# A memset on GpSimd behind each scatter of an edge-sorting graph kernel

## The chip, the core and the metric

The kernel runs on one core of a Trainium2 chip. The metric is the device time of one execution in microseconds (us); the median of several runs counts. The engines are TensorE (PE, with its weight loads PEld), VectorE (DVE), ScalarE (ACT), GpSimd (POOL) and SyncE (SP); each has its own instruction stream, and they wait for one another by semaphores.

## What is computed

3750 nodes with 256 features, 60000 edges, and four layers, each with a norm ahead of it and added to the nodes:

```python
x = x + _L0_gnn_ref(_layernorm(x), conv_weights, attn_l, attn_r, h_bias, src, dst, edge_type_8)  # 8 relations, 4 heads
x = x + _L0_ffn_ref(_layernorm(x)[None], ...)[0]      # shared MLP + top 2 of 4 experts, all four computed
x = x + _L1_gnn_ref(_layernorm(x), edge_attr_20, ...) # messages by source node, summed, then an MLP
x = x + _L1_ffn_ref(_layernorm(x)[None], ...)[0]      # top 2 of 16 experts
```

The first graph layer projects every node for each of eight relations, takes for each edge the projected rows of its source and destination, makes a softmax over the edges of a destination, and sums. The second graph layer needs the edges sorted by the other end.

## The kernel before

**Tiles and stages.** The nodes are 30 tiles of 128. The kernel is a row of stages; each ends with a barrier of all engines. The first stages load the edges, give each edge its place in an order by destination and in one by source, and make a record of it (4 numbers for the first table, 24 for the second). The records lie in SBUF as 128 rows by 469 columns and are written to the two tables in memory by scatters: one indirect DMA of GpSimd for each column, 128 records with 128 addresses.

**Who scatters when.** The class `Sender` (lines 279 to 302) issues a given number of columns on GpSimd, as a side program of another stage, in batches of 8. It uses two semaphores in turn, each scatter adds 16 to its batch's, and before a batch it waits for the batch before the last. At its end it waits for all. Nothing else in these stages runs on GpSimd, but for two operations ahead of it in the mixture. Its columns:

- table 0 (469): 20 while the order by source is ranked, 44 in the first norm, 405 in the projection;
- table 1 (255 of 469): 12 where the attention's result is joined, 26 in the second norm, 24 in the router of the mixture, 167 in the mixture, 26 in the third norm. The other 214 are sent by the attention itself, at line 817, between its gathers.

**The projection** (`project`, line 606). For each of 30 tiles TensorE makes eight relations, two matmuls each, and a small ninth product (line 714). It tells ScalarE and VectorE of each by an increment: eight of `mm` and one of `er_done` a tile. ScalarE moves five of the eight from PSUM (line 683), VectorE three (line 663) and the ninth (line 665), and SyncE stores the tile (line 642). TensorE waits for banks that come free. The counts in these waits are worked out in registers, as the tiles run in a loop.

**The norms** (`layer_norm`, line 305). VectorE reads the statistics of 30 tiles (line 332), normalises a tile (line 354), TensorE turns it and ScalarE keeps it.

**The router** (`route`, line 1072) has 60 small matmuls of TensorE and then a row of VectorE's operations. **The mixture** (`mixture`, line 1136) has ten groups of three tiles. In each TensorE gives 20 increments: 6 of the first layer, 5 of the second, 9 of the third. GpSimd adds a bias to all nodes (line 1189) before it begins to scatter.

**After them** come the attention (line 729, behind the projection), the second graph layer (its first GpSimd instruction is line 1415), and the last expert layer. The change doesn't touch these.

Of the kernel before, what the change touches and what calls it, by code (L numbers as in the profile page):

```python
# [14 lines left out]
P = 128  # L15
# [29 lines left out]
class Stage:  # L45
# [3 lines left out]
    def __init__(self, nc, name):  # L49
        self.nc, self.name, self.ctx, self.sems, self.open = nc, name, ExitStack(), [], None  # L50
# [28 lines left out]
class Chain:  # L79
# [5 lines left out]
    def __call__(self, ins):  # L85
        self.n += 1
        ins.then_inc(self.sem, 1)
        self.eng.wait_ge(self.sem, self.n)
# [27 lines left out]
def wait_positive(eng, sem, n):  # L116

    if not isinstance(n, int) or n > 0:
        eng.wait_ge(sem, n)
# [159 lines left out]
class Sender:  # L279


    BATCH = 8

    def __init__(self, nc, s, table, recs, addrs, first, columns):
        self.nc, self.table, self.recs, self.addrs = nc, table, recs, addrs
        self.first, self.columns = first, columns
        self.sent = [s.sem(f"sent{u}") for u in range(2)]

    def __call__(self, pool):
        batches = [range(i, min(i + self.BATCH, self.columns)) for i in range(0, self.columns, self.BATCH)]  # L290
        done = [0, 0]
        for n, batch in enumerate(batches):
            u = n % 2
            wait_positive(pool, self.sent[u], done[u])
            for i in batch:
                j = self.first + i
                self.nc.gpsimd.indirect_dma_start(  # L297
                    out=self.table, out_offset=bass.IndirectOffsetOnAxis(ap=self.addrs[:, j:j + 1], axis=0),
                    in_=self.recs[:, j, :], in_offset=None).then_inc(self.sent[u], 16)
            done[u] += 16 * len(batch)  # L300
        for u in range(2):
            wait_positive(pool, self.sent[u], done[u])
# [1740 lines left out]
```

## Time and profile before

| what | us |
|---|---|
| median of 3 runs | 4831.45 (4814.64 to 4866.49) |
| the profiled execution | 4803.32 |
| its span, first to last instruction | 4801.3 |
| GpSimd busy | 2252.0 (47%) |
| TensorE busy | 3068.2 (64%) |
| VectorE busy | 2066.0 (43%) |
| ScalarE busy | 1403.1 (29%) |

No engine is busy throughout, so the shares are means over stages with different limits. Read a stage by its timeline: what each engine did, how long it sat idle before it, and what by the profile ended that idle time ("remote" and "issue" are ends for which the profile shows no instruction of another engine). The span of an indirect DMA on GpSimd is the time GpSimd spends on it, not the transfer.

### The profile page before, as it was taken

How to read it: one execution, taken by the hardware profiler on the slowest of the kernel's cores; microseconds unless marked ns; L12 is line 12 of the kernel's file. 1: busy time of each engine (PE TensorE's matmuls, PEld its weight loads, DVE VectorE, ACT ScalarE, POOL GpSimd, SP SyncE). 2: the span in 40 equal slices, each digit the busy share in tenths (PEclk: the TensorE clock that was granted, in tenths of full speed). 3: DMA queues.
4: the chain of work that ended last, by engine and by line, in shares of the span. 5: the costliest groups of instructions: out<-in, count | busy, mean ns of one | idle time of the engine just before them, and what ended most of it. 6: DMA issues, size and time to landing. Idle time of an engine off the chain costs nothing. (4 is left out here: it accounts for less than half of the span.)

```text
span 4801.3 us, 65932 instructions
## 1 busy us (share of the span) xinstructions
PE 3068.2 (64%) x16144; PEld 2108.2 (44%) x16145; DVE 2066.0 (43%) x4938; ACT 1403.1 (29%) x3908; POOL 2252.0 (47%) x2199
## 2 busy tenths in 40 slices
PE   4201117776667777676662524759999998659997
PEld 1200106633333343333331413437777776348886
DVE  8200001255455565455555201358777775441110
ACT  0100002254445555454442101223332332302221
POOL 3677770144455555455454672145555553003443
PEclk7555558867777777777776656969999998769998
DMA  4100002311122222222240100032222222025664
GB/s 133 53 11 11 19 10 98 133 52 47 46 53 51 53 58 56 45 53 53 46 55 6 20 10 4 1 125 82 77 77 77 79 77 47 11 81 148 168 167 104
DMA packets 199075, 299.58 MB, mean 62 GB/s; under 512 B 58555, under 2 KB 144611, under 8 KB 198180
## 3 DMA queue, kind: packets, MB, share of 16 engines
q0 software_dynamic: 96448, 170.07, 16.2%
q1 hardware_dynamic: 102564, 128.84, 8.1%
q8 instruction: 19, 0.31, 0.0%
q14 instruction: 44, 0.36, 0.0%
HBM read 231.27 MB, written 71.26 MB: 63 GB/s over the span
## 5 line engine op out<-in xcount | busy, mean ns | idle before, releaser
L812 POOL DMA_INDIRECT att_got<-feat,att_rowidx x588 | 587.4, 999 | 928.3 <-ACT att_f L917 496.2
L1422 POOL DMA_INDIRECT conv_got<-xtab,conv_rowidx x500 | 482.1, 964 | 370.2 <-DVE conv_msg L1529 234.8
L297 POOL DMA_INDIRECT table<-l0a_rec,l0a_addr x469 | 474.5, 1012 | 236.0 <-issue 154.6
L709 PE MATMUL proj_ps<-proj_w,proj_xs 128*128 128x260 f32 x960 | 239.5, 410 | 504.9 <-issue 387.3
L1025 PE MATMUL att_pmax<-all_identb,att_away 128*128 128x512 bf16 x588 | 284.0, 483 | 365.7 <-ACT att_eT L961 229.6
L1474 PE MATMUL conv_pf<-conv_wf,conv_act 128*128 128x256 f32 x2000 | 466.0, 387 | 0.0
L976 PE MATMUL att_psum<-att_f,att_onehot 128*128 128x260 f32 x1176 | 435.5, 507 | 19.6 <-ACT att_f L917 16.1
L709 PEld LDWEIGHTS proj_ps<-proj_w,proj_xs 128*128 128x128 f32 x960 | 192.6, 204 | 541.5 <-issue 390.0
L1474 PEld LDWEIGHTS conv_pf<-conv_wf,conv_act 128*128 128x128 f32 x2000 | 390.1, 195 | 69.8 <-issue 1.9
L297 POOL DMA_INDIRECT table<-recs_rec,recs_addr x255 | 268.8, 1054 | 307.7 <-POOLq L61 194.5
L885 DVE TENSOR_REDUCE att_tmax<-att_pmax 128x4 f32<-128x2048 f32 x147 | 336.9, 2292 | 124.4 <-PE att_pmax L1027 94.4
L1440 ACT ACTIVATE conv_act<-conv_p,conv_bf 128x512 f32<-128x512 f32 x250 | 158.5, 684 | 577.5 <-PE conv_p L1466 548.5
L917 ACT ACTIVATE att_f<-att_got,att_ex 128x64 f32<-128x64 f32 x1176 | 311.0, 337 | 3.0 <-issue 1.4
L1907 PE MATMUL moe_p<-moe_xT,moe_w 128*128 128x128 f32 x2368 | 285.4, 279 | 32.7 <-DMA moe_w<-in_L_ffn_w 16.1
L663 DVE COPY proj_out<-proj_ps 128x260 f32<-128x260 f32 x90 | 38.4, 429 | 613.9 <-remote 370.6
L1025 PEld LDWEIGHTS att_pmax<-all_identb,att_away 128*128 128x128 bf16 x588 | 59.1, 100 | 545.6 <-issue 285.8
L1907 PEld LDWEIGHTS moe_p<-moe_xT,moe_w 128*128 128x128 f32 x2368 | 275.6, 195 | 40.1 <-issue 28.0
L976 PEld LDWEIGHTS att_psum<-att_f,att_onehot 128*128 128x128 f32 x1176 | 265.7, 250 | 62.3 <-ACT att_f L917 20.1
L1027 PE MATMUL att_pmax<-att_eT,att_select 32*128 32x512 bf16 x588 | 282.4, 480 | 0.0
L906 DVE TENSOR_TENSOR att_below<-att_e,att_terms 128x16 f32<-128x16 f32 x147 | 25.2, 171 | 538.0 <-remote 419.0
L1514 DVE TENSOR_TENSOR l2b_agg<-l2b_agg,conv_psum 128x256 f32 x500 | 210.6, 421 | 96.2 <-issue 55.5
L817 POOL DMA_INDIRECT table<-recs_rec,recs_addr x214 | 214.8, 1004 | 65.2 <-issue 65.2
(351 smaller groups left out, 5199.1 us busy)
## 6 DMA issues: line engine op xcount, KB each, us to landing
moe_w<-in_L_ffn_w SPq DMA_DIRECT2D x96, 512.0 KB
feat<-proj_out SPq DMA_DIRECT2D x30, 1040.0 KB
att_got<-feat,att_rowidx POOLq DMA_INDIRECT x588
conv_got<-xtab,conv_rowidx POOLq DMA_INDIRECT x500
xtab<-ln_row SPq DMA_DIRECT2D x60, 128.0 KB
table<-l0a_rec,l0a_addr POOLq DMA_INDIRECT x469
table<-recs_rec,recs_addr POOLq DMA_INDIRECT x469
table<-l0a_empty SPq DMA_DIRECT2D x25, 240.0 KB
```

Source lines behind the costliest of these rows:

```text
L297: self.nc.gpsimd.indirect_dma_start(out=self.table, out_offset=bass.IndirectOffsetOnAxis(ap=self.addrs[:, j:j + 1], axis=0), in_=self.recs ...
L709: ins = nc.tensor.matmul(ps[r % 7][:, 0:FW], xs[u][:, k, :], w[:, k, r, :], start=(k == 0), stop=(k == 1))
L812: nc.gpsimd.indirect_dma_start(out=got[u][:, k, :], out_offset=None, in_=feat, in_offset=bass.IndirectOffsetOnAxis(ap=rowidx[:, g * K + k: ...
L817: nc.gpsimd.indirect_dma_start(out=table1, out_offset=bass.IndirectOffsetOnAxis(ap=addr1[:, i:i + 1], axis=0), in_=rec1[:, i, :], in_offse ...
L885: v.tensor_reduce(tmax[:, :], pmax[:, :, :, :].rearrange("p k h e -> p h k e"), AX.XY, ALU.max).then_inc(tmax_ready, 1)
L917: nc.scalar.activation(f[(u - 3) % 2][:, k, h, 0:HD], got[s3][:, k, h * HD:(h + 1) * HD], ACT.Copy, scale=ex[:, k, h:h + 1]).then_inc(last ...
L976: ins = nc.tensor.matmul(psum[:, 0:HEADS * H1], oh[s3][:, k, :], flat(f[(u - 3) % 2][:, k, :, :]), start=(k == 0), stop=(k == K - 1))
L1025: nc.tensor.matmul(pmax[:, k, :, :], away[s1][:, k, :], bcast(c["identb"][:, :], [[0, HEADS], [1, P]]), start=True, stop=False)
L1027: ins = nc.tensor.matmul(pmax[:, k, :, :], select[:, k:k + 1].broadcast_to([ROWS, P]), eT[(u - 1) % 2][:, :, :], start=False, stop=True)
L1422: nc.gpsimd.indirect_dma_start(out=got[g % 3][:, k, :], out_offset=None, in_=xtab, in_offset=bass.IndirectOffsetOnAxis(ap=rowidx[:, g * K ...
L1474: ins = nc.tensor.matmul(pf[b][:, k, :], act1[s3][:, h, (2 * b + k) * P:(2 * b + k + 1) * P], wf2[:, h, :], start=(h == 0), stop=(h == 1))
L1907: ins = nc.tensor.matmul(ps[w][:, j * P:(j + 1) * P], wt[w][:, k, j * P:(j + 1) * P], xT[w][:, k, :], start=(k == 0), stop=(k == 1))
```

## The change

`Sender` gets a tile of 128x128 f32 and a semaphore of its own. Behind each scatter GpSimd waits for the memset behind the scatter before, and does a memset of the tile. The tile is read by nobody. All users of `Sender` change with it: 724 scatters. The attention's own scatters (line 817) stay as they are.

```diff
 class Sender:
     BATCH = 8
     def __init__(self, nc, s, table, recs, addrs, first, columns):
         self.nc, self.table, self.recs, self.addrs = nc, table, recs, addrs
         self.first, self.columns = first, columns
         self.sent = [s.sem(f"sent{u}") for u in range(2)]
+        self.pause, self.paused = s.sb("pause", [P, 128]), s.sem("paused")

     def __call__(self, pool):
         batches = [range(i, min(i + self.BATCH, self.columns)) for i in range(0, self.columns, self.BATCH)]
-        done = [0, 0]
+        done, pauses = [0, 0], 0
         for n, batch in enumerate(batches):
             u = n % 2
             wait_positive(pool, self.sent[u], done[u])
...
                 self.nc.gpsimd.indirect_dma_start(
                     out=self.table, out_offset=bass.IndirectOffsetOnAxis(ap=self.addrs[:, j:j + 1], axis=0),
                     in_=self.recs[:, j, :], in_offset=None).then_inc(self.sent[u], 16)
+                wait_positive(pool, self.paused, pauses)
+                self.nc.gpsimd.memset(self.pause[:, :], 0.0).then_inc(self.paused, 1)
+                pauses += 1
             done[u] += 16 * len(batch)
```

## Rows read from the trace of the kernel before

**Rows 1.** the page, busy tenths of TensorE in 40 slices of 120 us

```profile
PE   4201117776667777676662524759999998659997
```

**Rows 2.** the page's groups: operation, count | busy, mean ns | idle before

```profile
L297 POOL DMA_INDIRECT table<-l0a_rec,l0a_addr x469 | 474.5, 1012 | 236.0 <-issue 154.6
L297 POOL DMA_INDIRECT table<-recs_rec,recs_addr x255 | 268.8, 1054 | 307.7 <-POOLq L61 194.5
```

**Rows 3.** timeline of GpSimd, projection: start, duration, operation [idle before <-releaser]

```profile
177.56 0.97 POOL L297 DMA_INDIRECT table<-l0a_rec,l0a_addr  x1 [18.54 <-POOLq L61]
...
722.03 0.97 POOL L297 DMA_INDIRECT table<-l0a_rec,l0a_addr  x1 [0.30 <-issue]
```

**Rows 4.** timeline of three engines, one tile of the projection

```profile
276.02 8.73 PE L709 MATMUL proj_ps<-proj_w,proj_xs 128*128 128x260 f32 x28 [42.81 <-issue]
...
298.63 0.39 ACT L683 ACTIVATE proj_out<-proj_ps 128x260 f32<-128x260 f32 x1 [10.68 <-remote]
309.13 0.39 ACT L683 ACTIVATE proj_out<-proj_ps 128x260 f32<-128x260 f32 x1 [10.11 <-remote]
...
353.94 0.43 DVE L663 COPY proj_out<-proj_ps 128x260 f32<-128x260 f32 x1 [66.31 <-remote]
```

**Rows 5.** timeline of ScalarE and VectorE behind the projection's last scatter

```profile
744.53 0.39 ACT L683 ACTIVATE proj_out<-proj_ps 128x260 f32<-128x260 f32 x1 [10.81 <-remote]
750.15 1.10 DVE L663 COPY proj_out<-proj_ps 128x260 f32<-128x260 f32 x3 [59.21 <-remote]
```

**Rows 6.** windows of the projection: busy us, granted clock, DMA share, GB/s

```profile
core 0: us, PE busy (x) PEld busy (x) DVE busy (x) ACT busy (x) POOL busy (x), PEclk, DMA share, GB/s
177.50:723.00 545.50, 74.37 (x252) 60.04 (x252) 27.19 (x32) 15.03 (x39) 409.68 (x405) 0.55 0.09 21
723.00:750.00 27.00, 0.00 (x0) 0.00 (x0) 0.00 (x0) 1.16 (x3) 0.00 (x0) 0.50 0.00 0
750.00:938.00 188.00, 177.75 (x828) 153.20 (x828) 35.20 (x96) 53.67 (x137) 0.00 (x0) 0.98 0.40 136
```

**Rows 7.** timeline of GpSimd: first instruction in norms, router and convolution

```profile
103.27 0.96 POOL L297 DMA_INDIRECT table<-l0a_rec,l0a_addr  x1 [17.39 <-POOLq L61]
...
2590.34 0.97 POOL L297 DMA_INDIRECT table<-recs_rec,recs_addr  x1 [3.73 <-SPq L58]
...
2638.67 0.97 POOL L297 DMA_INDIRECT table<-recs_rec,recs_addr  x1 [15.51 <-POOLq L61]
...
3103.83 0.97 POOL L297 DMA_INDIRECT table<-recs_rec,recs_addr  x1 [179.01 <-POOLq L61]
...
3164.82 6.50 POOL L1415 MEMSET l2b_agg<- 128x7680 f32 x1 [28.08 <-POOLq L61]
```

**Rows 8.** timeline of TensorE: where it comes free, router and mixture

```profile
2672.34 4.43 PE L1103 MATMUL route_pl<-route_gw,l_xnT 128*128 128x4 f32 x21 [1.23 <-issue]
...
2942.46 1.22 PE L1239 MATMUL mixf_bank<-mixf_w,mixf_s 128*128 128x256 f32 x2 [31.98 <-ACT mixf_h L1269]
```

**Rows 9.** timeline of TensorE (mixture's groups) and of SyncE's queue

```profile
2977.95 2.84 PE L1219 MATMUL mixf_bank<-l_xnT,mixf_w 128*128 x8 [0.81 <-DVE all_x_res L1301]
...
2998.20 2.84 PE L1219 MATMUL mixf_bank<-l_xnT,mixf_w 128*128 x8 [0.82 <-DVE all_x_res L1301]
...
938.81 0.34 SPq L798 DMA_DIRECT2D att_recs<-table  x1
```

**Rows 10.** GpSimd: memset of this shape, by form; the mixture's timeline

```profile
L169 POOL MEMSET all_upto<- 128x128 f32 x1 | 0.2, 196 | 0.0
...
2693.94 16.43 POOL L1189 TENSOR_TENSOR all_x_res<-all_x_res,mixf_b 128x7680 f32<-128x7680 f32 x1 [9.00 <-DMA mixf_b<-in_L_ffn_sb]
2710.53 1.07 POOL L297 DMA_INDIRECT table<-recs_rec,recs_addr  x1 [0.17 <-issue]
```

**Rows 11.** timeline: VectorE in the mixture, GpSimd in the attention's join

```profile
2694.36 16.06 DVE L1283 TENSOR_TENSOR mix_top<-mix_top 128x30 f32<-128x30 f32 x1
...
2551.74 8.30 POOL L297 DMA_INDIRECT table<-recs_rec,recs_addr  x1 [0.30 <-issue]
```

## The prediction, made before the changed kernel ran

> **What bounds the kernel now.** I read the page first: its slices, then its costliest groups. In the slices the reader is to see a hole. TensorE is at most 10% busy in the third to sixth slice (240 to 720 us) and 20 to 50% from 2520 to 3000 us, with 60% or more on either side [rows 1]. The groups name what runs there: 469 and 255 scatters from line 297, about 1 us each on GpSimd, which is what the change touches [rows 2].
>
> Next the timeline of GpSimd in the projection stage. The first of its 405 scatters starts at 177.56, the last at 722.03, and each is 0.97 us of work behind a gap of 0.30, a beat of 1.27 us [rows 3]. Then the other engines in the same stretch. TensorE does 28 matmuls (seven of a tile's eight relations) in one go from 276.02. They are finished by 285, yet ScalarE empties the first bank at 298.63, the next at 309.13, and VectorE gets to the sixth at 353.94 [rows 4]. Each step of a tile comes about 11.2 us after the one before, whichever engine takes it, and the waits are put down to "remote". An order from TensorE thus reaches the others only one at a time, 11.2 us apart.
>
> What holds them up is not the data. After the last scatter nothing more moves (DMA share 0.00 from 723 to 750, GpSimd idle), but ScalarE still steps at 744.53 and everything is let go at 750.15 [rows 5, 6]. After that 828 matmuls (23 tiles of 36) take 188 us, 8.2 us a tile, against 252 matmuls (7 tiles) in the 545 us before [rows 6].
>
> So there is a queue in front of the semaphores, and it has a measurable pace. In the router stage 24 scatters start at 2638.67 and TensorE comes free at 2672.34: 33.7 us, 1.40 a scatter. In the mixture 167 start at 2710.53 and TensorE moves again at 2942.46: 231.9 us, 1.39 a scatter [rows 7, 8, 10]. The projection's 405 from 177.56 to 750.15 give 1.41 [rows 3, 5]. I read it thus: what a scatter sends to the semaphores (its 16 increments, by the code) takes 1.40 us to get through, one arrives every 1.27 us, so 0.13 us of backlog is added by each, and TensorE's increments stand behind it.
>
> **The change part by part.** Nothing is removed or reordered. Behind each of 724 scatters stand a wait and a memset of 128x128 f32 on GpSimd. The wait is for the memset behind the scatter before, so it is met when reached and I take 0; if GpSimd's own increment stood in the same queue, it would hold GpSimd until the backlog is a scatter long, which costs no more than the pace of 1.40. One more increment beside 16 would make that 1.40 x 17/16 = 1.49.
>
> The memset itself: 195 ns for this shape [rows 10]. Around it lie two gaps. From the end of a computing instruction to the next scatter there is 0.17, and that scatter then takes 1.07 instead of 0.97 [rows 10]. From a scatter's end to a memset there is no row. Its bounds are 0 (the gap from memset to memset) and 0.30 (scatter to scatter [rows 3]). So the new beat lies between 0.195 + 0.17 + 1.07 = 1.435 and 1.735. Of the 0.30 at least 0.17 belongs to the start of the next scatter, which leaves up to 0.13; I take 0.085, between that and nothing, and get a beat of **1.52 us**. It lies above 1.40: the queue drains between scatters and the backlog doesn't form. If the memset were wholly hidden in the 0.30, the beat would remain 1.27.
>
> What is gained is the work that now waits until after the scatters and will run beside them; what is paid is 0.25 us x n in each stage where GpSimd then ends last.
>
> Projection (405): before, from 177.56 to the load that opens the next stage at 938.81 is 761.3 us [rows 3, 9]. After, TensorE's 30 tiles at 8.2 us are 246 us and lie hidden under 405 x 1.52 = 615.6. The scatters took 31 us more than 405 x 1.27 before, partly from the queue itself; I carry 10 of it, and 3 for the last landing. 629 us, gain 132. Its feature stores, on SP's queue, run beside the scatters at one per 8.2 us, their pace after 750.
>
> Mixture (167): before, 2710.53 to the next stage at 3103.83, 393.3 us [rows 7, 10]. A group of three tiles takes 20.25 us where nothing disturbs it [rows 9], so the nine left take 182 us, under 167 x 1.52 + 3 = 257. Gain 136.
>
> The small stages: first norm (44) 74.3 us from 103.27 to 177.56, after 44 x 1.52 + 5 = 72, gain 2; second norm (26) 48.3 us from 2590.34 to 2638.67, after 45, gain 3; router (24), 4, since the matmuls are no longer held to 2672; third norm (26) 61.0 us from 3103.83 to 3164.82, after 43 on GpSimd but some 50 for VectorE's own work, an estimate, gain 10 [rows 3, 7]. In the attention's join (12), VectorE's big operations hold the scatters (8.30 us for one [rows 11]) and memsets will be held there too: loss 3. The first 20, in the ranking, cost 5 us on GpSimd while VectorE ranks on: 0, and 5 if that cover is gone.
>
> In the norms a memset can also meet VectorE. Line 1283 takes 16.06 us on 128x30 while GpSimd's 16.43 us operation runs [rows 10, 11]: the two do exclude each other there. The Trainium skill ("SBUF — State Buffer", section "Who interferes with whom") says that GpSimd and VectorE's two-port modes share a pair of ports as an exclusive lock, and names tensor_scalar, the norms' operation, among those that can take it. By that rule each of the norms' 90 operations could wait one memset of 0.195, in all 18 us, and the time would be 4563. No scatter of before stands beside those operations, and I leave it out.
>
> Sum: 132 + 136 + 2 + 3 + 4 + 10 - 3 = 284 us. The profiled execution took 4803.3 us (span 4801.3 and 2 around it); the median of the runs shown, 4831.45, is 28 above, and I make the forecast against the median: 4831 - 284 = 4547, rounded to **4545**.
>
> **The rivals.**
>
> *The pause costs the whole gap.* The beat becomes 1.735 and the queue is still gone. 692 scatters (all but the hidden 20 and the join's 12) x 0.215 = 149 us less gained: 4694. For it: every pair of scatters on the page shows 0.30. Against: memsets follow each other without a gap.
>
> *Slower: the increments are held as long as scatters flow at all.* Then the place is TensorE's orders to ScalarE and VectorE in the projection, a pause lets none through, the same work is left at the end of every stage and GpSimd is later by 692 x (1.52 - 1.40) = 83 us: 4914. For it: the 11.2 us step is the same from 298 to 744. Against: the release comes at 1.40 us times the number of scatters in three stages of very different length, which is a pace and not a lock. It decides from a step of 615.6 / 270 = 2.3 us (30 tiles x 9 orders of TensorE): slower steps leave tiles behind.
>
> *No change: the memset hides in the gap.* If GpSimd's sequencer is what fills the 0.30, the memset fits into it, the beat remains 1.27 and so does the backlog: 4831. It decides at a beat of 1.40. Against: 0.17 of the gap also follows a long computing instruction, which a sequencer would have had time to prepare for.
>
> **How the numbers follow.** Forecast 0.70, whole gap 0.13, slower 0.12, no change 0.05. A measurement of this kernel tells about 1% (48 us) from no change. The forecast and the whole gap are faster: 0.83; same 0.05; slower 0.12. Range: at the pace of the queue itself (1.40) the gain grows by 692 x 0.12 = 83, 4462; at 1.735 it is 4694. With some 15 to 25 for the shared ports and the clock of later stages I give 4450 to 4720, which leaves out the last two rivals, 0.17.
>
> **What would show it.** Right: 724 memsets of about 195 ns; 1.43 to 1.74 us between scatters of the projection; ScalarE's evictions there about 0.9 us apart inside a tile, not 11.2; TensorE done with the projection before the last scatter; its next stage opening near 806; the mixture taking near 257 us. Wrong: a beat under 1.40 with steps that grow along the stage (no change), or steps above 2.3 us at a beat above 1.40 (slower). A beat above about 1.93 (284 / 692 more than 1.52) would eat the whole gain.

## The result, and the profile after

| | before | after |
|---|---|---|
| median of 10 runs each, us | 4818.68 (4757.36 to 4866.49) | 4706.95 (4645.52 to 4755.79) |
| span of the profiled execution | 4801.3 | 4713.1 |
| mean granted clock of TensorE | 0.769 | 0.774 |

The ratio is 0.9762, 95% interval 0.9698 to 0.9826: faster, by 112 us between the medians, though the interval leaves open whether by 2%. The forecast was 284 us.

The first view is the page's slices of the kernel after, 40 slices of 118 us.

```profile
PE   4221336666676767667762545669989998659897
```

Against [rows 1], the third to sixth slice are no longer 0 1 1 1 but 2 1 3 3. The hole is shallower, not gone.

The second view groups GpSimd's instructions by line in the kernel after: operation, count | busy us, mean ns | idle before.

```profile
L299 POOL DMA_INDIRECT table<-l0a_rec,l0a_addr x469 | 465.5, 993 | 155.2 <-issue 83.5 <-SPq L58 45.4 <-POOLq L61 26.3
L303 POOL MEMSET proj_pause<- 128x128 f32 x405 | 89.1, 220 | 14.9 <-remote 13.5 <-issue 0.8
```

The scatters (line 299, line 297 before) take 993 ns on the mean, not longer than the 1012 of [rows 2]. A memset takes 220 ns. The third view, GpSimd's timeline in the projection, shows how they stand together (start, duration, operation, idle before):

```profile
174.79 0.97 POOL L299 DMA_INDIRECT table<-l0a_rec,l0a_addr  x1 [8.53 <-POOLq L61]
175.76 0.22 POOL L303 MEMSET proj_pause<- 128x128 f32 x1
176.15 0.98 POOL L299 DMA_INDIRECT table<-l0a_rec,l0a_addr  x1 [0.17 <-issue]
177.12 0.22 POOL L303 MEMSET proj_pause<- 128x128 f32 x1
177.51 0.97 POOL L299 DMA_INDIRECT table<-l0a_rec,l0a_addr  x1 [0.17 <-issue]
...
751.76 0.97 POOL L299 DMA_INDIRECT table<-l0a_rec,l0a_addr  x1 [0.17 <-issue]
```

A memset begins where the scatter ends, with no gap. Behind it stand 0.17 us, and the next scatter takes its usual 0.97. The beat is 0.97 + 0.22 + 0.17 = **1.36 us**. That is under the pace of 1.40 that the prediction had read from three stages; the forecast was 1.52. The beat here, and below, is what GpSimd does between its waits. Over the whole projection, waits included, a scatter came every 1.43 us, against 1.35 before: the hold-up reaches GpSimd too, so the mean over a stage doesn't tell a held stage from a free one.

So the queue still builds up. ScalarE's evictions in one tile of the projection (timeline, after):

```profile
303.27 0.39 ACT L688 ACTIVATE proj_out<-proj_ps 128x260 f32<-128x260 f32 x1 [3.18 <-issue]
307.52 0.39 ACT L688 ACTIVATE proj_out<-proj_ps 128x260 f32<-128x260 f32 x1 [3.87 <-remote]
311.78 0.39 ACT L688 ACTIVATE proj_out<-proj_ps 128x260 f32<-128x260 f32 x1 [3.87 <-remote]
316.71 0.39 ACT L688 ACTIVATE proj_out<-proj_ps 128x260 f32<-128x260 f32 x1 [4.54 <-remote]
```

They are 4.3 to 4.9 us apart, put down to the same "remote" as the 10.5 us steps of [rows 4]. The window of the projection (busy us of each engine with counts, granted clock, DMA share, GB/s) counts what TensorE got done beside the scatters:

```profile
core 0: us, PE busy (x) PEld busy (x) DVE busy (x) ACT busy (x) POOL busy (x), PEclk, DMA share, GB/s
175.00:750.00 575.00, 165.70 (x576) 134.26 (x576) 40.30 (x68) 36.53 (x95) 487.10 (x805) 0.61 0.13 37
```

576 matmuls of the 1080 (30 tiles of 36), against 252 by 750 us in [rows 6]. The other 504 are left for behind the scatters. The next stage opens at 872.33 on SyncE's queue, 697.5 us behind the first scatter (before 761.3 [rows 3, 9]):

```profile
872.33 0.34 SPq L803 DMA_DIRECT2D att_recs<-table  x1
```

In the mixture TensorE still waits long, 20.83 and 20.77 us, where 31.98 stood in [rows 8]:

```profile
2780.21 1.22 PE L1244 MATMUL mixf_bank<-mixf_w,mixf_s 128*128 128x256 f32 x2 [20.83 <-issue]
...
2867.52 1.22 PE L1244 MATMUL mixf_bank<-mixf_w,mixf_s 128*128 128x256 f32 x2 [20.77 <-issue]
```

By stage, read from GpSimd's timelines of both kernels: from a stage's first scatter to GpSimd's first instruction of the next stage (the projection's end is SyncE's first load of records, the router's the mixture's first scatter).

| stage (scatters) | before | after | gain | forecast |
|---|---|---|---|---|
| projection (405) | 761.3 | 697.5 | 63.8 | 132 |
| mixture (167) | 393.3 | 365.1 | 28.2 | 136 |
| first norm (44) | 74.3 | 69.5 | 4.8 | 2 |
| second norm (26) | 48.3 | 45.9 | 2.4 | 3 |
| router (24) | 71.9 | 68.2 | 3.7 | 4 |
| third norm (26) | 61.0 | 56.5 | 4.5 | 10 |
| join (12) | 39.9 | 40.6 | -0.7 | -3 |

The two large stages miss by 176 us together, and that is the error of the forecast. The attention, whose code the change leaves alone, took 1605.5 us before and 1622.2 after in these two executions (from GpSimd's first gather to the join's first scatter), so a difference of some 17 us between single profiles elsewhere says nothing.

### The profile page after: what moved, and what is told of

It is laid out like the page before. It is cut to its first block and busy times, and to the rows that moved or that the text cites. A ratio compares the mean times of both kernels' runs of the same rounds, so it can differ in the third digit from the quotient of the medians.

```text
span 4713.1 us, 66656 instructions
## 1 busy us (share of the span) xinstructions
PE 3099.0 (66%) x16144; PEld 2121.7 (45%) x16145; DVE 2072.7 (44%) x4938; ACT 1406.9 (30%) x3908; POOL 2402.4 (51%) x2923
## 5 line engine op out<-in xcount | busy, mean ns | idle before, releaser
L714 PE MATMUL proj_ps<-proj_w,proj_xs 128*128 128x260 f32 x960 | 261.9, 437 | 418.6 <-DVE proj_out L668 213.3
L714 PEld LDWEIGHTS proj_ps<-proj_w,proj_xs 128*128 128x128 f32 x960 | 206.7, 219 | 462.8 <-DVE proj_out L668 215.7
```

The lines of the kernel that those rows point to most:

```text
L714: ins = nc.tensor.matmul(ps[r % 7][:, 0:FW], xs[u][:, k, :], w[:, k, r, :], start=(k == 0), stop=(k == 1))
```

## The experiments

The theory after the result: indirect DMAs pass something that also holds up TensorE's orders at one per about 1.40 us; what counts is GpSimd's mean beat, its waits left out, against that pace. Rivals: the memset's own presence matters and not its length; the pace comes from the number of records, from the writes to memory, or from the scatters waiting in GpSimd's semaphores.

**Longer memsets.** Only the tile is widened, to 256 and to 192 columns:

```diff
-        self.pause, self.paused = s.sb("pause", [P, 128]), s.sem("paused")
+        self.pause, self.paused = s.sb("pause", [P, 256]), s.sem("paused")
```

> Only the memset is longer: 128x256 in place of 128x128, about 0.12 us more (195 and 312 ns for these shapes in the trace of before), so the beat of the scatters rises from the 1.36 us that the changed kernel shows to 1.48. Pace (the semaphores get through one scatter in 1.40 us, the backlog forms only below that): the steps of 4 to 6 us in the projection vanish, projection 405 x 1.48 + 11 = 610 us in place of 696, mixture 167 x 1.48 + 3 = 250 in place of 365, in all about 4500 us, 4450 to 4560. Held as long as scatters flow: steps stay, GpSimd is later by 692 x 0.12, about 4790. One order let through by each pause, whatever its length: steps stay at 4 to 6 us, 4700 to 4760.

> The memset is 128x192, so that the beat is about 1.42 us, just above the pace of 1.40. Pace: nearly no backlog, the shortest beat that clears it, 4450 to 4520 us, about 30 below the 128x256 memset; steps of the projection under 2 us. If the increments of the other engines take a good part of the same path, 1.42 isn't enough, steps of 2 to 5 us stay and it is slower than the 128x256 memset. One order per pause: as with 128x128, 4690 to 4730.

256 columns: 4504.19 us, ratio to the kernel before 0.9369 (0.9308 to 0.943). 192 columns: 4541.9 us, 0.9464 (0.9381 to 0.9547). GpSimd's timeline and ScalarE's evictions with 256 columns:

```profile
300.43 0.34 POOL L303 MEMSET proj_pause<- 128x256 f32 x1
300.93 0.98 POOL L299 DMA_INDIRECT table<-l0a_rec,l0a_addr  x1 [0.16 <-issue]
```

```profile
294.54 0.39 ACT L688 ACTIVATE proj_out<-proj_ps 128x260 f32<-128x260 f32 x1 [0.79 <-PE proj_ps L714]
295.42 0.39 ACT L688 ACTIVATE proj_out<-proj_ps 128x260 f32<-128x260 f32 x1 [0.49 <-PE proj_ps L714]
296.30 0.39 ACT L688 ACTIVATE proj_out<-proj_ps 128x260 f32<-128x260 f32 x1 [0.49 <-PE proj_ps L714]
```

The beat is 1.47 to 1.48 us, and the steps are gone: evictions 0.88 us apart, released by TensorE itself and no longer by "remote". Its 1080 matmuls of the projection are all done in the window to 750 us:

```profile
175.00:750.00 575.00, 230.72 (x1080) 199.02 (x1080) 62.38 (x128) 70.49 (x180) 506.52 (x769) 0.71 0.21 64
```

The next stage's first load, on SyncE's queue, comes at 787.99: the projection takes 787.99 - 177.30 = 610.7 us and the mixture 253.2. With 192 columns the beat is 1.42 us; the window shows 1044 matmuls, but orders are still held at times: the median step between ScalarE's evictions is 2.1 us, and 22 of 145 are over 9. A memset lengthened by 109 ns made the kernel faster.

**Just below the pace, and well above it.** 160 and 320 columns, in the same line. These two ran on a chip on which the kernel before took 4996.75 us, so of their whole times only the ratios are compared with the others.

> Memsets of 128x160. By the widths measured (220 ns at 128 columns, 275 at 192, 329 at 256, about 0.85 ns a column) one takes 247 ns and the beat is 0.97 + 0.247 + 0.17 = 1.39 us. Theory (the queue of indirect DMAs passes one per 1.40 us, and only the mean beat against that counts): just short of the pace, so most of the backlog is gone but steps of some 2 to 4 us remain; 4570 to 4660 us, between the 4707 of 128 columns and the 4542 of 192. Rival (anything in the gap frees the path, its length hardly matters): the time stays within 1% of that of 128 columns, above 4660.

> Memsets of 128x320. One takes 384 ns and the beat is 0.97 + 0.384 + 0.17 = 1.52 us, 0.055 us more than with 256 columns. Theory (past the pace nothing is left to win, and each further nanosecond is paid once per scatter on the stages that GpSimd then sets): 0.055 x 720 pairs = 40 us more than the 4504 of 256 columns, 4530 to 4560 us; the TensorE steps of the projection stay gone. Rival (the path still drains faster the slower it is fed, without a pace): the time falls further, below 4500 us.

160 columns (memset 247 ns, beat 1.39): ratio 0.9808 (0.9707 to 0.9909), no different from 128 columns. I had expected most of the gain, 4570 to 4660 us, 0.95 to 0.97 of before; that missed. Evictions are 7.1 us apart (timeline of ScalarE), and the window shows 513 matmuls:

```profile
301.99 0.39 ACT L688 ACTIVATE proj_out<-proj_ps 128x260 f32<-128x260 f32 x1 [6.00 <-remote]
309.05 0.39 ACT L688 ACTIVATE proj_out<-proj_ps 128x260 f32<-128x260 f32 x1 [6.67 <-remote]
```

The rival had the time right, but its reason (the length hardly matters) falls with 192 and 256 columns.

320 columns (382 ns, beat 1.52): ratio 0.9423 (0.9274 to 0.9572), and the steps stay gone. The ratio alone can't tell this from 256 columns, but the stages can: the projection takes 813.95 - 181.36 = 632.6 us, 21.9 more, which is 0.054 x 405, and the mixture 262.1, 8.9 more, 0.053 x 167. Past the point where the steps are gone, each nanosecond is paid once per scatter. A tile of 128x512 doesn't fit: it wants 2048 bytes a partition where the ranking leaves 1420, so 320 columns is the widest that ran.

The two large stages, read from single profiles as above, show where that point lies without the whole times of different chips. The memsets grow evenly over these runs (220, 247, 275, 329 and 382 ns):

| columns | beat | projection | mixture |
|---|---|---|---|
| no memset | 1.27 | 761.3 | 393.3 |
| 128 | 1.36 | 697.5 | 365.1 |
| 160 | 1.39 | 706.5 | 363.1 |
| 192 | 1.42 | 593.6 | 304.3 |
| 256 | 1.47 | 610.7 | 253.2 |
| 320 | 1.52 | 632.6 | 262.1 |

In the projection there is an edge: 27 ns more of memset bring nothing from 128 to 160 columns, and the next 28 ns bring 113 us. In the mixture nearly half of what 256 columns gain over 160 is still missing at 1.42 (51 of 110 us), so 1.40 is not a sharp limit there.

**The same pause in lumps.** Eight memsets behind each batch of eight scatters, none between:

```diff
                     in_=self.recs[:, j, :], in_offset=None).then_inc(self.sent[u], 16)
+            for i in batch:
                 wait_positive(pool, self.paused, pauses)
```

> As many memsets of 128x128 as in the changed kernel, but eight in a row behind each batch of eight scatters, so that the scatters of a batch follow each other at 1.27 us again. Eight memsets in a row take 1.8 to 2.6 us, 12 to 12.8 us a batch, a mean beat of 1.50 to 1.60. Pace (only the mean beat counts, against 1.40): the backlog grows to 8 x 0.13 = 1 us in a batch and is gone at its end, steps at most 2 us, about 4500 to 4570 us. If what helps is a memset between two scatters: the scatters stand as they did before, steps of 11 us, 4819 + 83 or more.

4524.96 us, 0.9407 (0.9361 to 0.9452). Scatters inside a batch are back at 1.27, the eight memsets take 2.06 us together, and the mean beat of the two large stages is 1.51 to 1.53:

```profile
300.94 0.96 POOL L299 DMA_INDIRECT table<-l0a_rec,l0a_addr  x1 [0.30 <-issue]
301.89 2.06 POOL L304 MEMSET proj_pause<- 128x128 f32 x8
304.11 0.97 POOL L299 DMA_INDIRECT table<-l0a_rec,l0a_addr  x1 [0.16 <-issue]
305.39 0.97 POOL L299 DMA_INDIRECT table<-l0a_rec,l0a_addr  x1 [0.31 <-issue]
```

So it isn't the memset's place between two scatters that helps, but the mean rate over some scatters. The same 724 memsets of 128x128 bring 6% in lumps and 2.4% singly: a single memset hides 0.13 us of itself in the gap of 0.30, in lumps that happens once in eight, and the eight take 2.06 us rather than 8 x 0.22 = 1.76.

**Half the records.** From the kernel before, without memsets: the addresses and records of 64 partitions only.

```diff
-                    out=self.table, out_offset=bass.IndirectOffsetOnAxis(ap=self.addrs[:, j:j + 1], axis=0),
-                    in_=self.recs[:, j, :], in_offset=None).then_inc(self.sent[u], 16)
+                    out=self.table, out_offset=bass.IndirectOffsetOnAxis(ap=self.addrs[0:64, j:j + 1], axis=0),
+                    in_=self.recs[0:64, j, :], in_offset=None).then_inc(self.sent[u], 16)
```

> The kernel before, with scatters of 64 records in place of 128: half of the records are not written, so it leaves out work and its result is not the reference's. Each scatter still adds 16 to its semaphore. If the 16 increments set the pace, the release stays at 1.40 us a scatter: TensorE free in the router 33.6 us behind the first scatter, in the mixture about 234, in the projection about 567, and steps of 11 us. If the records' descriptors set it, the pace is 0.7 us, below any beat: no backlog and steps under 1 us.

One execution, 4794.07 us. The router stage, GpSimd's first scatter and the point where TensorE comes free:

```profile
2616.44 0.91 POOL L297 DMA_INDIRECT table<-recs_rec,recs_addr  x1 [23.38 <-POOLq L61]
...
2650.11 9.77 PE L1103 MATMUL route_pl<-route_gw,l_xnT 128*128 128x4 f32 x46 [0.53 <-issue]
```

33.7 us for 24 scatters, 1.40, as in [rows 7, 8], though GpSimd now issues them at 1.21. The mixture (free at 2930.31, 236.5 us behind its first scatter) gives 1.42 and the projection (752.12, 564.9 us) 1.39. The pace doesn't depend on whether a DMA has 64 or 128 records. The Trainium skill ("DMA: Bandwidth & Descriptors", section "Why a DMA increments its semaphore by 16 and not by 1") says that a DMA issued from GpSimd posts all its 16 increments whatever the transfer's shape. The unchanged 1.40 agrees with that, but no run here shows that the increments are what takes the time.

**Gathers in place of scatters.** From the kernel before: 128 rows of 4 numbers are read from the first table instead of written to a table. The cut leaves out the scratch tile `taken`, the second table's users being turned to the first, and a smaller clearing tile that makes room.

```diff
-                    out=self.table, out_offset=bass.IndirectOffsetOnAxis(ap=self.addrs[:, j:j + 1], axis=0),
-                    in_=self.recs[:, j, :], in_offset=None).then_inc(self.sent[u], 16)
+                    out=self.taken[:, u * 8 + i % 8, :], out_offset=None, in_=self.table,
+                    in_offset=bass.IndirectOffsetOnAxis(ap=self.addrs[:, j:j + 1], axis=0)).then_inc(self.sent[u], 16)
```

> The kernel before, but the 724 scatters are gathers of 128 rows of 4 numbers into a scratch tile, with the same increments; the records aren't written, so it leaves out work and its result is not the reference's. If each indirect DMA of GpSimd brings the 1.40 us, whichever way it goes: steps near 11 us and release at 1.40 us a gather, as before. If it comes from the writes to memory: no steps, the projection ends with GpSimd's 405 x 1.27 = 515 us plus the held scatters.

One execution, 4825.57 us, and the router's release again: TensorE comes free at

```profile
2682.72 6.57 PE L1104 MATMUL route_pl<-route_gw,l_xnT 128*128 128x4 f32 x31 [1.23 <-issue]
```

33.5 us behind the first gather at 2649.21, 1.40 for each of 24; the mixture's 234.7 and the projection's 567.7 us give 1.41 and 1.40. Writing to memory is not the cause.

**Waiting for the scatter before the last.** The kernel before, without memsets, with batches of one:

```diff
-    BATCH = 8
+    BATCH = 1
```

> The kernel before, without a memset, with batches of 1 scatter in place of 8, so that at most two scatters are under way and GpSimd waits for the one before the last. Pace: the queue can hold no more than two scatters, so the steps fall from 11.2 to under 3 us with no pause at all; the beat becomes 1.40 or half of a scatter's time to its semaphore, whichever is more; 4480 to 4650 us. If the memset itself does something else (the ports, GpSimd's cores) that lets orders through, then nothing is gained here: 4820 or more, with steps near 11 us.

4652.91 us, 0.9697 (0.9607 to 0.9788). The two large stages came out differently. In the projection GpSimd waited some 3 us about once per tile of TensorE's, as long as TensorE had tiles: to 452 us the mean beat, waits included, was 1.96, and all 1080 matmuls were done by then. The other 262 scatters follow at 1.28, with nothing beside them to hold up; the stage took 622.9 us. In the mixture the waits were met at once, the beat stayed at 1.30, and TensorE's steps of 11.2 us were back (382.2 us). GpSimd in the projection and TensorE in the mixture:

```profile
233.44 0.97 POOL L297 DMA_INDIRECT table<-l0a_rec,l0a_addr  x1 [3.33 <-DMA table<-l0a_rec,l0a_addr]
...
242.07 0.97 POOL L297 DMA_INDIRECT table<-l0a_rec,l0a_addr  x1 [3.84 <-DMA table<-l0a_rec,l0a_addr]
```

```profile
2649.72 1.54 PE L1229 MATMUL mixf_bank<-mixf_h,mixf_e2w 128*64 128x384 f32 x2 [8.35 <-issue]
2660.91 1.54 PE L1229 MATMUL mixf_bank<-mixf_h,mixf_e2w 128*64 128x384 f32 x2 [9.66 <-issue]
2672.11 1.54 PE L1229 MATMUL mixf_bank<-mixf_h,mixf_e2w 128*64 128x384 f32 x2 [9.66 <-issue]
```

This is the run that speaks against a part of my reading. In the mixture each scatter waits for the one before the last, and at a beat of 1.3 that one's semaphore was seen within some 2.6 us, while TensorE's orders took 11.2. There the backlog in which TensorE's orders stand is not in front of the scatters' own semaphores. In the projection these did come late, once per tile; what made them late is not shown.

**Two lengths.** 192 columns in the projection, 256 elsewhere. The tile takes its width from the new argument, and the projection passes 192:

```diff
-    def __init__(self, nc, s, table, recs, addrs, first, columns):
+    def __init__(self, nc, s, table, recs, addrs, first, columns, pause=256):
```

> The 128x192 memset in the projection, where the 128x192 run took 594 us against 611 with 128x256, and the 128x256 memset elsewhere, where orders of TensorE were still slow at 128x192. Pace: 17 us under the 128x256 memset, about 4485 us (4460 to 4520). No rival but that the difference is lost in the spread of the attention stage, which took 1582 to 1633 us in profiles so far with its code unchanged.

4519.19 us, 0.9355 (0.9314 to 0.9397); the projection took 785.52 - 177.09 = 608.4 us, the mixture 252.8. It is the same as 256 columns throughout, within the intervals. The 17 us didn't come: the projection with 192 columns took 593.6 us in one profile and 608.4 in this one. 128x256 is the version to keep, at a ratio of 0.9369 against 0.9762 for the change as made.

## Why the prediction was right or wrong

**The bound** was read rightly. The hole in TensorE's slices lies where the scatters of `Sender` run, and it closes as they are slowed, though not evenly: 252, 576, 513, 1044 and 1080 matmuls in the projection by 750 us at beats of 1.27, 1.36, 1.39, 1.42 and 1.475.

**The pace** held in the main: "1.40 a scatter" separates 1.39 (0.981) from 1.42 (0.946), and half the records or gathers leave it as it is. As a limit it is not sharp. The range's lower end took a beat at the pace itself as the best case, but at 1.42 the mixture took 304.3 us where 1.475 gave 253.2.

**What stands in the queue** is only partly so. "A queue in front of the semaphores", fed by the scatter's "16 increments", would have held the scatters' own semaphores too; with batches of one it didn't in the mixture. What is shown is that a run of indirect DMAs, issued faster than one per 1.40 us, holds up orders between engines, with 64 or 128 records, written or read. Which part of a DMA does it was not tried, as every kernel here kept 16 increments to a DMA.

It is not only what others are to receive that is held. In the first norm VectorE takes the statistics of 30 tiles in a loop in which it waits for no other engine (line 332, later 337). Timeline of VectorE before, and with 256 columns:

```profile
147.59 0.43 DVE L332 BATCH_NORM_STATS2 ln_st<-all_x_res  x1 [5.14 <-issue]
153.19 0.43 DVE L332 BATCH_NORM_STATS2 ln_st<-all_x_res  x1 [5.17 <-issue]
```

```profile
105.66 14.70 DVE L337 BATCH_NORM_STATS2 ln_st<-all_x_res  x30 [2.12 <-PEq L61]
```

Beside scatters at 1.27 us the loop took 50.6 us, from 102.98; without the backlog, 14.7.

The profile's own record of semaphore increments points to a rival that no run here tests. Of the 6480 increments of the projection's 405 scatters it kept 922 before, 1150 with 128 columns, 1175 with 160 and 1406 with 192, but 4373 with 256, 4977 with 320 and 5793 with batches of one. In the mixture batches of one left 359 of 2672. Records are lost where orders are held. Recording the increments may therefore have a part in the hold-up. Each time on record has a profiled span beside it, so none shows what happens without it.

**The beat** is the step that failed. "0.195 + 0.17 + 1.07", plus 0.085 for the gap in front of the memset, gave 1.52 with a lower bound of 1.435; it measured 1.36. Three terms of it are off: the memset took 0.220 and not 0.195; the gap in front of it was nothing; the scatter behind it took 0.97. The last undid the bound. The 1.07 came from a single row, the mixture's first scatter behind a long operation [rows 10], and was carried over to every scatter, although the projection's own rows [rows 3] said 0.97. The mixture's first scatter of after, at 2655.38 behind the same kind of operation, takes 1.00, and the next ones 0.98. With 0.97 the same sum gives a lower bound of 0.97 + 0.17 + 0.195 = 1.335, on the wrong side of 1.40, and the question whether the pause is long enough would have been the main one. The wait for the memset before, taken at 0, cost 14.9 us in the projection, put down to "remote" (line 303 in the second view of the kernel after): now and then GpSimd's own increment seems to come late too. At 320 columns the same row has 0.2 us, so past the pace the wait is free.

**The gains** were worked out for a beat past the pace, and for that they were right. With the measured beat of 256 columns, the prediction's form gives 405 x 1.475 + 13 = 610 us for the projection (610.7 measured) and 167 x 1.475 + 3 = 249 for the mixture (253.2). At the forecast beat itself, 1.52, the kernel with 320 columns took 632.6 and 262.1 us there against 629 and 257. The sum of 284 us is nearly what 256 columns gained (297 between the medians of their chip). It was the forecast of another kernel than the one that ran.

**The rivals.** *The whole gap*: no, the beat fell short instead of going over. *Slower, held as long as scatters flow*: no; at 1.475 the evictions are 0.88 us apart, which a lock would not allow. *No change, the memset hides in the gap*: its condition came true in part. 0.13 of the 0.30 hid part of the memset, and the beat stayed under 1.40. But its consequence did not, as it put no change below 1.40 and the ratio is 0.9762. At 1.36 a scatter adds 0.04 us of backlog rather than 0.13, and an order waits 4 to 5 us instead of 11. That this is why over a third of the gain came is argued, not shown: 160 columns, at 1.39, should then have come much closer to 192, and their steps were 6 to 7 us.

**The range** of 4450 to 4720 holds 4707, but by luck: its upper end stood for a beat that is too long, and the kernel came near it with one that is too short.

**The shared ports.** I had left out 18 us that the Trainium skill's rule ("SBUF — State Buffer", section "Who interferes with whom") could cost in the norms. The trace shows some of it. VectorE's normalising operation, grouped by line, before and after, and with 320 columns (operation, count | busy us, mean ns):

```profile
L354 DVE TENSOR_SCALAR ln_row<-all_x_res,ln_rstd,ln_shift 128x256 f32 (+1 forms) x120 | 45.4, 412 | 15.8 <-PE ln_turned L378 7.1 <-issue 2.8 <-remote 2.5
```

```profile
L359 DVE TENSOR_SCALAR ln_row<-all_x_res,ln_rstd,ln_shift 128x256 f32 (+1 forms) x120 | 47.5, 422 | 61.0 <-issue 19.1 <-PE ln_turned L383 17.5 <-remote 10.7
```

```profile
L359 DVE TENSOR_SCALAR ln_row<-all_x_res,ln_rstd,ln_shift 128x256 f32 (+1 forms) x120 | 60.1, 534 | 11.9 <-PE ln_turned L383 7.2 <-DMA xtab<-ln_row 2.5 <-issue 0.8
```

10 ns more for each with the change, 2.1 us in all, and 122 ns more, 14.7 us, with memsets of 382 ns. The trace agrees with the rule in direction; the change as made pays 2.1 of the 18 us, and the norms still became shorter.

## What to carry to other kernels

When one engine issues small indirect DMAs without a pause and others wait for one another beside it, compare the issue beat with the pace at which the stage is let go (here 1.27 against 1.40 us): if the beat is the shorter, slowing the issuer past the pace makes the kernel faster, and beyond that each nanosecond is paid. Most of the gain comes only once the pace is passed, so a pause must be sized from the beat that it really makes, and tried a little longer than it seems to need (here 1.47, as at 1.42 the mixture was still held in part). A duration for a sum is taken from the many rows of the same stretch, not from the one row that stands behind an unusual neighbour.

## What the runs showed of the hardware

- In these profiled executions indirect DMAs of GpSimd hold up orders between other engines and let them go at 1.40 us for each DMA, with 128 or 64 records, written or read, though GpSimd issues one in 1.21 to 1.27 us. An engine in a loop without a wait for another is held too.
- Memsets of 247 ns (beat 1.39) gain 2%, of 275 ns (1.42) 5%: in the projection that is the whole step, in the mixture about half of it.
- A memset begins at the very end of an indirect DMA on GpSimd, and 0.17 us stand behind it instead of the 0.30 between two DMAs: 220 ns of memset lengthen the beat by only 90 ns.
- Memsets of 128x128, 192, 256 and 320 f32 took 220, 275, 329 and 382 ns between scatters, and 196 [rows 10] by themselves.
